# The fourth score bank of a step behind the query projection, its mask behind the low halves, its exponentials behind the query copy

## The chip, the cores and the metric

One core of one Trainium2 chip runs one launch. The metric is the device time of the launch in microseconds (us), the median of several runs. Durations inside the kernel come from one profiled execution, whose clock starts at the span's start. The engines are PE (TensorE, matmuls), DVE (VectorE), ACT (ScalarE), POOL (GpSimd) and SP (SyncE, which here only issues DMAs). Each works through its own list of instructions in order, and they meet only at semaphores.

## What is computed

The reference is one transformer layer over 4 x 512 rows of width 512: a layer norm, causal attention with 32 query heads and 8 key and value heads of width 128, and a mixture of 8 experts of which 2 are taken per row. Cut to what matters here:

```python
q = (hidden_states @ w_q).reshape(B, S, Hkv, g, D)
scores = jnp.einsum('bqhgd,bkhd->bhgqk', q, k) * scale
scores = jnp.where(causal, scores, -jnp.inf)
probs = jax.nn.softmax(scores.astype(jnp.float32), axis=-1)
attn = jnp.einsum('bhgqk,bkhd->bqhgd', probs, v)
return attn.reshape(B, S, Hq * D) @ w_o          # attention
y = jnp.take_along_axis(relu(x @ W_e + b_e), top_idx)   # experts, mean of two
out = x + attention(xn) + experts(xn)
```

## The kernel before

Every product of 32-bit accuracy is made from 16-bit halves: each operand is split into a high and a low half, and three matmuls (high by high, high by low, low by high) add up in one bank of PSUM. So most results take two engines: ACT copies the high half out of PSUM, and DVE subtracts it from the bank to get the low half.

Up to about 329 us the kernel makes keys and values and runs the experts. Then comes the attention loop that the change touches. There are 32 iterations (8 key heads by 4 batches) of 4 steps, 128 in all, and step m handles one tile of 128 query rows (32 positions of each of 4 heads, four times over). The tile number is i = m % 4 (in the last iteration the tiles come in the order 2, 3, 1, 0). Because of the causal mask the width grows with the tile: four chunks of 32(4i+1) to 32(4i+4) keys. In tile 0 all four chunks share one score bank, in tile 1 they take two banks, and in tiles 2 and 3 each chunk has a bank of its own (`FILLS`, L52). There are three score banks, filled in turn, so the fourth bank of tiles 2 and 3 is the first one over again, and PE may fill it only when DVE has masked the first (`s_masked`, L1533).

Each engine runs a loop over n = -7 to 131 (DVE to 132) and in one pass works on several steps at once, a software pipeline whose order is written out by hand:

- PE, pass n (L1576): the scores of step n+2 (`fill_scores`), one query product of 12 matmuls (`fill_q`, head n+7), the product of probabilities and values of step n-1 (`fill_o`, tile `att`), and the output product of step n-3 (`fill_out`, 12 matmuls). Query and output products take turns in three banks (gen0, gen1, outb), so `fill_out` waits for `q_ready`: DVE must have taken the low half of the query product of the pass before. `fill_o` waits for the transposed probabilities (`pt_ready`).
- DVE, pass n (L1297): add the mask to the score banks of step n+2 and find the row maxima (`mask_rows`, L1235), negate them (L1241), in some passes the small scale work below, then `q_low` (L1248), `o_low` (L1253), `add_out` (L1266), `p_low` of step n+1 (L1275 to L1289, seven instructions) and last the reciprocals of the row sums of step n+2 (`inverse_sums`, L1295), which wait for the exponentials of that step.
- ACT, pass n (L865): the four exponentials of step n+2 (`exps`, L832), which wait for the negated maxima, the high half of the query product (`q_high`, L841), of the attention product (`o_high`, L846), and the high half of the probabilities (`p_high`, L860), which waits for the reciprocals.
- SP turns the probabilities of a step by a DMA transpose as soon as `p_low` is done. POOL splits weights and adds the rows of the experts. In most passes with such an addition it is released by `add_out` of that pass.

Once in 16 passes each (7 times each in all) the next group's query and output weights get their scale. The DVE takes maxima (`group_max`, L1166) in passes 2, 3, 10 and 11 of 16, PE turns a column in passes 4 and 12 and spreads it in 5 and 13, and DVE works the scales out of it in passes 6 and 14, whose step has tile 0: `group_q_scales` ends at L1177 and `group_o_scales` at L1183. Since the spread column lies in the bank that `fill_o` will write, PE's `fill_o` of passes 6 and 14 waits for those scales (`a_scaled`).

Of the kernel before, what the change touches and what calls it, by code (L numbers as in the profile page):

```python
# [24 lines left out]
def attention_moe(nc, x, w_q, w_k, w_v, w_o, w_gate, b_gate, w_e, b_e, out):  # L25
# [8 lines left out]
    QT = S // P  # L34
# [26 lines left out]
    FIRST_FILL = [0]  # L61
# [5 lines left out]

    PR_AT = [sum(width(c) for c in range(CT * i)) for i in range(QT + 1)]
    PS_AT = [CT * P * i * (i + 1) // 2 for i in range(QT + 1)]

    def fill_number(m, u):
        return FIRST_FILL[m] + u
# [20 lines left out]
    with ctx:  # L93
# [142 lines left out]
        def q_bank(qi):  # L236
            return work[2 * qi % 3]
# [90 lines left out]
        def q_turn(n):  # L328

            return n + 7 if 0 <= n + 7 < STEPS else None  # L330
# [3 lines left out]
        def is_step(m):  # L334
            return 0 <= m < STEPS
# [349 lines left out]
        def _(act):  # L685
# [152 lines left out]
            def q_high(qi):  # L838
                it, r = qi // R, qi % R
                act.wait_ge(q_filled, qi + 1)  # L840
                act.activation(qT[:, it % 2, HI, :, r, :], q_bank(qi)[:, :].rearrange("p (c q) -> p c q", q=CH),  # L841
                               ACT.Copy).then_inc(q_hi, 1)

# [19 lines left out]
                last.then_inc(p_hi, 1)  # L863

            for n in range(FIRST_STEP, LAST_STEP + 1):  # L865
                if is_step(n + 2):
                    exps(n + 2)
                if q_turn(n) is not None:
                    q_high(q_turn(n))
                if is_step(n - 1):  # L870
                    o_high(n - 1)
                if is_step(n + 2):
                    p_high(n + 2)
                g, at = next_group(n)
                if at in (Q_SCALE, Q_SCALE + 1):
                    for r in range(2):
                        group_q_hi(g, 2 * (at - Q_SCALE) + r)
                if at in (O_SCALE, O_SCALE + 1):
                    for r in range(2):
                        group_o_hi(g, 2 * (at - O_SCALE) + r)  # L880

        @block.vector
        def _(dve):
# [334 lines left out]
                if i in (27, 28, 29, 30):  # L1218
                    first_o_lo(i - 27)

            def mask_rows(m):
                it, i = m // QT, tile_of(m)
                if m == QT - 1:
                    for r in range(RING):
                        dve.wait_ge(y_stored[r], 16 * len(range(r, NS, RING)))
                if it:
                    dve.wait_ge(p_split, QT * (it - 1) + i + 1)
                for u, chunks in enumerate(FILLS[i]):
                    f = fill_number(m, u)
                    dve.wait_ge(s_filled, f + 1)  # L1230
                    at = 0
                    for c in chunks:
                        w = width(CT * i + c)
                        a = sum(width(CT * i + d) for d in range(c))
                        ins = dve.tensor_tensor_reduce(pr[i][:, a:a + w], sco[score_bank(f)][:, at:at + w],  # L1235
                                                       causal[:, S - w:S], 1.0, LOWEST, ALU.add, ALU.max,
                                                       rowmax[:, i, c:c + 1])
                        at += w
                    ins.then_inc(s_masked, 1)
                dve.wait_ge(s_masked, FIRST_FILL[m + 1])  # L1240
                dve.tensor_scalar(negmax[:, i, :], rowmax[:, i, :],  # L1241
                                  neg_score_scale[:, (it // B) % 2:(it // B) % 2 + 1], None,
                                  ALU.mult).then_inc(bias_ready, 1)
# [7 lines left out]
            def o_low(m):  # L1251
                dve.wait_ge(o_hi, m + 1)
                dve.tensor_tensor(oT[:, m % QT, LO].rearrange("p r (c q) -> p c r q", c=CT),  # L1253
                                  att[m % 2][:, :].rearrange("p (c r q) -> p c r q", c=CT, r=R),
                                  oT[:, m % QT, HI].rearrange("p r (c q) -> p c r q", c=CT),
                                  ALU.subtract).then_inc(o_ready, 1)
# [38 lines left out]
                dve.reciprocal(rinv[:, i, :], rowsum[:, i, :]).then_inc(rinv_done, 1)  # L1295

            for n in range(FIRST_STEP, LAST_STEP + 2):  # L1297
                if is_step(n + 2):
                    mask_rows(n + 2)
                g, at = next_group(n)  # L1300
                if at in (Q_TURN + 1, O_TURN + 1):
                    spread_reduce(for_q(g) if at == Q_TURN + 1 else for_o(g), att[(n - 1) % 2])
                if at == Q_SCALE:
                    group_q_scales(g, att[(n - 1) % 2])
                if at == O_SCALE:
                    group_o_scales(g, att[(n - 1) % 2])
                if q_turn(n - 1) is not None:
                    q_low(q_turn(n - 1))
                if is_step(n - 2):
                    o_low(n - 2)  # L1310
                if is_step(n - 4):
                    add_out(n - 4)
                if is_step(n + 1):
                    p_low(n + 1)
                if is_step(n + 2):
                    inverse_sums(n + 2)
                if at == Q_MAX - 1:
                    group_max(g, WQ[g], 0, 0)
                if at == O_MAX - 1:
                    group_max(g, WO[g], 1, 0)  # L1320
                if at == Q_MAX:
                    group_max(g, WQ[g], 0, 1)
                    spread_mask(for_q(g))
                if at == O_MAX:
                    group_max(g, WO[g], 1, 1)
                    spread_mask(for_o(g))

        @block.tensor
        def _(pe):
# [190 lines left out]
                                              lambda c, k=k: xt[:, c, k, b * S:(b + 1) * S]) for k in range(KT)]  # L1520
                         ).then_inc(q_filled, 1)

            def fill_scores(m):
                it, i = m // QT, tile_of(m)
                if m % QT == 0:
                    pe.wait_ge(q_ready, R * (it + 1))
                    pe.wait_ge(k_loaded[it % 2], 16 * (it // 2 + 1))
                if m == 0:
                    pe.wait_ge(y_out, NS)
                for u, chunks in enumerate(FILLS[i]):  # L1530
                    f = fill_number(m, u)
                    if f >= 3:
                        pe.wait_ge(s_masked, f - 2)  # L1533
                    at = 0
                    for c in chunks:
                        w = width(CT * i + c)
                        ins = products(sco[score_bank(f)][:, at:at + w],
                                       [(lambda a: qT[:, it % 2, a, CT * i + c].rearrange("p r q -> p (r q)"),
                                         lambda k: kT[it % 2][:, k, 0:w])])
                        at += w  # L1540
                    ins.then_inc(s_filled, 1)
# [33 lines left out]

            for n in range(FIRST_STEP, LAST_STEP + 1):  # L1576
                if is_step(n + 2):
                    fill_scores(n + 2)
                if q_turn(n) is not None:
                    fill_q(q_turn(n))  # L1580
                g, at = next_group(n)
                if is_step(n - 1):
                    if at == Q_TURN + 1:
# [43 lines left out]
```

## Time and profile before

| | us |
|---|---|
| median of 3 runs | 1368.33 (1367.27 to 1368.34) |
| the profiled execution | 1367.37 |
| its span | 1365.5 |
| PE busy | 1345.2, 99% of the span |
| DVE busy | 1033.2, 76% |
| ACT busy | 861.2, 63% |
| idle of PE in front of score matmuls, released by a row maximum of DVE | 5.5, in 7 places |

A timeline row gives the start, the length, the engine, the line and what was written from what, with the number of instructions merged into it. Matmuls overlap their neighbours: a row of twelve lasts 2.75 us, and the next one starts 2.59 us after it did. The chain view gives those starts without the overlap. "sco" rows are scores, "gen" or "outb" from "xt" is the query product, "att" the product with the values, "gen" or "outb" from high_half and low_half the output product.

### The profile page before, as it was taken

The page shows a single profiled execution, that of the slowest core. Times are in us where ns is not written, and L with a number is a line of the kernel's source. Part 1 is how long each engine was busy: PE and PEld are TensorE (multiplying, and loading weights), DVE is VectorE, ACT ScalarE, POOL GpSimd, SP SyncE. Part 2 cuts the span into 40 slices and gives each one's busy share as a digit, 9 for nine tenths or more (in the row PEclk, how much of TensorE's full clock was granted, in tenths as well). Part 3 has the DMA queues.
Part 4 walks back from the last instruction along what each step waited for, and adds up shares of the span by engine and source line. Part 5 has one row for each costly group of instructions (what it writes and reads, how often), then busy time and mean ns, then how long its engine had stood idle before and what let it go on. Part 6 is the DMA issues. An engine that isn't in the chain of part 4 may idle for free.

```text
span 1365.5 us, 23573 instructions
## 1 busy us (share of the span) xinstructions
PE 1345.2 (99%) x7881; PEld 690.5 (51%) x7881; DVE 1033.2 (76%) x3068; ACT 861.2 (63%) x2063; POOL 343.0 (25%) x309
## 2 busy tenths in 40 slices
PE   8999999999999999999999999999999999999998
PEld 3554445554455555554555455554555555555544
DVE  7678633334889878898879897879778787887775
ACT  5562535555776767676766767666767676767673
POOL 3155623321042503151214232232303030303000
PEclk9999999999999999999999999999999999999999
DMA  7885356652667666575657575657565555655568
GB/s 248 264 283 185 101 167 212 201 172 58 139 136 142 143 130 133 117 165 120 149 107 158 122 161 99 156 101 161 107 147 111 120 115 121 130 118 100 112 110 216
DMA packets 428118, 199.22 MB, mean 146 GB/s; under 512 B 369184, under 2 KB 385568, under 8 KB 427872
## 3 DMA queue, kind: packets, MB, share of 16 engines
q1 hardware_dynamic: 422320, 179.11, 56.6%
q0 software_dynamic: 5680, 18.62, 4.7%
q8 instruction: 65, 1.06, 0.3%
q14 instruction: 53, 0.43, 0.1%
HBM read 78.40 MB, written 35.39 MB: 83 GB/s over the span
## 4 chain that ended last, share of the span: by engine, by line
PE 86%; DVE 10%; DMA 2%; ACT 1%; issue 1%; SPq 0%; DVEq 0%
PE gen L1334 29%; PE sco L1334 22%; PE outb L1334 14%; PE att L1558 12%; PE sco L1363 4%; DVE low_half L1275 3%; DVE high_half L1235 2%; PE gen L1363 2%; DMA low_half<-low_half 1%; DVE half_max L1166 1%; PE att L1423 1%; DVE acc L1266 1%; DVE low_half L1253 1%; DVE low_half L1248 1%; DMA high_half<-in_L_attn_w_v_dram 1%; ACT high_half L832 1%
## 5 line engine op out<-in xcount | busy, mean ns | idle before, releaser
L832 ACT ACTIVATE high_half<-high_half,negmax,score_scale 128x160 f32<-128x160 f32 (+15 forms) x512 | 307.2, 601 | 192.7 <-DVE negmax L1241 192.6
L1235 DVE CUSTOM_DVE_ANT_0 high_half<-sco,causal 128x160 f32<-128x160 f32 (+15 forms) x512 | 197.7, 438 | 156.5 <-PE sco L1334 155.8
L860 ACT ACTIVATE low_half<-high_half,rinv 128x160 f16<-128x160 f32 (+15 forms) x512 | 224.7, 510 | 101.7 <-DVE rinv L1295 100.0
L1275 DVE SCALAR_TENSOR_TENSOR low_half<-high_half,rinv,low_half 128x32 f16<-128x32 f32 (+12 forms) x608 | 276.5, 520 | 0.0
L1334 PE MATMUL gen<-xt,high_half 128*128 128x512 f16 x1116 | 255.9, 379 | 0.0
L541 POOL TENSOR_SCALAR high_half<-high_half,cscale 128x512 f32<-128x512 f32 x64 | 100.1, 1564 | 554.2 <-ACT high_half L804 282.0
L1334 PE MATMUL gen<-high_half,low_half 128*128 128x512 f16 x1020 | 233.9, 379 | 0.5 <-issue 0.5
L1558 PE MATMUL att<-low_half,high_half 128*128 128x512 f16 (+2 forms) x1344 | 208.6, 303 | 2.8 <-DMA low_half<-low_half 2.8
L1334 PE MATMUL sco<-high_half,low_half 128*128 128x32 f16 (+15 forms) x1536 | 201.6, 279 | 5.6 <-DVE rowmax L1235 5.5
L1558 PEld LDWEIGHTS att<-low_half,high_half 128*128 128x128 f16 x1344 | 125.8, 98 | 105.7 <-DMA low_half<-low_half 4.2
L1334 PEld LDWEIGHTS gen<-xt,high_half 128*128 128x128 f16 x1116 | 108.1, 98 | 118.8
L1334 PEld LDWEIGHTS sco<-high_half,low_half 128*128 128x128 f16 x1536 | 121.0, 98 | 79.9 <-DVE rowmax L1235 13.6
L1334 PEld LDWEIGHTS gen<-high_half,low_half 128*128 128x128 f16 x1020 | 96.3, 98 | 101.1 <-issue 0.6
L1334 PE MATMUL outb<-high_half,low_half 128*128 128x512 f16 x516 | 118.4, 379 | 1.2 <-DVE low_half L1248 1.2
L1334 PE MATMUL outb<-xt,high_half 128*128 128x512 f16 x516 | 118.4, 379 | 0.0
L1334 PE MATMUL sco<-low_half,high_half 128*128 x468 | 107.2, 379 | 0.7 <-issue 0.7
L832 ACT ACTIVATION_READ_ACCUMULATOR high_half<-high_half,negmax,score_scale 128x1 f32 x512 | 95.5, 187 | 0.0
L846 ACT ACTIVATE low_half<-att 128x512 f16<-128x512 f32 x128 | 75.2, 588 | 31.9 <-PE att L1558 30.7
L1253 DVE TENSOR_TENSOR low_half<-att,low_half 128x512 f16<-128x512 f32 x128 | 87.1, 680 | 3.6 <-ACT low_half L846 3.6
L1159 DVE SCALAR_TENSOR_TENSOR high_half<-sco,cundo,high_half 128x512 f32<-128x512 f32 x39 | 29.3, 751 | 76.2 <-PE sco L1334 71.5
L1334 PEld LDWEIGHTS outb<-xt,high_half 128*128 128x128 f16 x516 | 50.1, 98 | 55.0
L544 POOL TENSOR_TENSOR high_half<-high_half 128x512 f16<-128x512 f32 x64 | 74.4, 1163 | 5.3
(159 smaller groups left out, 1434.8 us busy)
## 6 DMA issues: line engine op xcount, KB each, us to landing
yrows<-high_half SPq DMA_DIRECT2D x39, 256.0 KB, 2.8
vrows<-high_half SPq DMA_DIRECT2D x32, 256.0 KB, 3.3
krows<-high_half SPq DMA_DIRECT2D x32, 256.0 KB, 2.2
high_half<-in_L_attn_w_q_dram SPq DMA_DIRECT2D x32, 256.0 KB, 3.6
high_half<-krows SPq DMA_DIRECT2D x32, 256.0 KB, 3.2
high_half<-vrows SPq DMA_DIRECT2D x32, 256.0 KB, 3.4
high_half<-in_L_attn_w_o_dram SPq DMA_DIRECT2D x32, 256.0 KB, 3.5
low_half<-in_L_ffn_W_e_dram SPq DMA_DIRECT2D x6, 1024.0 KB, 7.4
```

The costliest lines, as they stand in the source:

```text
L541: pool.tensor_scalar(src, src, cscale[:, col:col + 1], None, ALU.mult).then_inc(pool_chain, 1)
L544: pool.tensor_tensor(low, src, high, ALU.subtract).then_inc(ready, 1)
L832: last = act.activation(row, row, ACT.Exp, bias=negmax[:, i, c:c + 1], scale=score_scale[:, (it // B) % 2:(it // B) % 2 + 1], accum_out=ro ...
L846: act.activation(oT[:, m % QT, HI].rearrange("p r (c q) -> p c r q", c=CT), att[m % 2][:, :].rearrange("p (c r q) -> p c r q", c=CT, r=R), ...
L860: last = act.activation(ps_split[i][:, HI, c, 0:w], pr[i][:, at:at + w], ACT.Copy, scale=rinv[:, i, c:c + 1])
L1159: dve.scalar_tensor_tensor(out=y[:, i % RING, :], in0=ybank[i % RING][:, :], scalar=cundo[:, bass.ds(e + WE[0], 1)], in1=be[:, bass.ds(e, ...
L1235: ins = dve.tensor_tensor_reduce(pr[i][:, a:a + w], sco[score_bank(f)][:, at:at + w], causal[:, S - w:S], 1.0, LOWEST, ALU.add, ALU.max, r ...
L1253: dve.tensor_tensor(oT[:, m % QT, LO].rearrange("p r (c q) -> p c r q", c=CT), att[m % 2][:, :].rearrange("p (c r q) -> p c r q", c=CT, r= ...
L1275: return dve.scalar_tensor_tensor(out=dst, in0=pr[i][:, at + src:at + src + n], scalar=rinv[:, i, c:c + 1], in1=p[:, HI, c, src:src + n], ...
L1334: ins = pe.matmul(dst, stat(a), mov(b), start=(i == 0 and m == 0), stop=(i == n - 1 and m == len(PARTS) - 1))
L1363: ins = pe.matmul(bank[:, :], xt[:, x, k, t0:t0 + P], wv[half][:, k, y, :], start=(k == 0 and m == 0), stop=(k == KT - 1 and m == len(PART ...
L1558: ins = pe.matmul(bank[:, c0 * P:c1 * P], v, p, start=(n == 0), stop=(n >= len(passes) - 4), skip_group_check=True)
```

## The change

In steps with tile 2 or 3 the fourth score bank (`banks_behind`) is handled later than the first three (`banks_ahead`). PE fills it behind the query product. DVE masks it, and then negates the maxima, behind `q_low` and `o_low`. ACT makes the four exponentials of such a step behind `q_high`. Since PE still reads the old queries for the fourth bank when the query product of the iteration after next is there, `q_high` of that iteration's first head gets a wait for the scores. Steps with tile 0 or 1 stay as they are.

```diff
+    def banks_ahead(m):
+        return range(min(3, len(FILLS[tile_of(m)])))
+
+    def banks_behind(m):
+        return range(3, len(FILLS[tile_of(m)]))
...
             def q_high(qi):
                 it, r = qi // R, qi % R
                 act.wait_ge(q_filled, qi + 1)
+                if it >= 2 and r == 0:
+                    act.wait_ge(s_filled, FIRST_FILL[QT * (it - 1)])
...
             for n in range(FIRST_STEP, LAST_STEP + 1):
-                if is_step(n + 2):
+                late = is_step(n + 2) and len(banks_behind(n + 2)) > 0
+                if is_step(n + 2) and not late:
                     exps(n + 2)
                 if q_turn(n) is not None:
                     q_high(q_turn(n))
+                if late:
+                    exps(n + 2)
...
             for n in range(FIRST_STEP, LAST_STEP + 2):
+                late = is_step(n + 2) and len(banks_behind(n + 2)) > 0
                 if is_step(n + 2):
-                    mask_rows(n + 2)
+                    mask_rows(n + 2, banks_ahead(n + 2))
+                if is_step(n + 2) and not late:
+                    negate_maxima(n + 2)
...
                 if is_step(n - 2):
                     o_low(n - 2)
+                if late:
+                    mask_rows(n + 2, banks_behind(n + 2))
+                    negate_maxima(n + 2)
...
             for n in range(FIRST_STEP, LAST_STEP + 1):
                 if is_step(n + 2):
-                    fill_scores(n + 2)
+                    fill_scores(n + 2, banks_ahead(n + 2))
                 if q_turn(n) is not None:
                     fill_q(q_turn(n))
+                if is_step(n + 2):
+                    fill_scores(n + 2, banks_behind(n + 2))
```

PE's list in pass 5 of 16 (a step with tile 3), before. The names are tiles, the last number is the width, and what a row waits for stands in brackets:

```order
L1334 MATMUL sco<-high_half,low_half 128x480 [waits s_masked]
L1334 MATMUL sco<-high_half,low_half 128x480 x2
L1334 MATMUL sco<-high_half,low_half 128x512 [waits s_masked]
L1334 MATMUL sco<-high_half,low_half 128x512 x2
L1334 MATMUL gen<-xt,high_half 128x512 [waits out_added]
L1334 MATMUL gen<-xt,high_half 128x512 x11
L1558 MATMUL att<-low_half,high_half 128x256 [waits v_stacked1,v_loaded1,o_ready,pt_ready0,a_diag]
```

The same place with the change:

```order
L1356 MATMUL sco<-high_half,low_half 128x480 [waits s_masked]
L1356 MATMUL sco<-high_half,low_half 128x480 x2
L1356 MATMUL gen<-xt,high_half 128x512 [waits out_added]
L1356 MATMUL gen<-xt,high_half 128x512 x11
L1356 MATMUL sco<-high_half,low_half 128x512 [waits s_masked]
L1356 MATMUL sco<-high_half,low_half 128x512 x2
L1581 MATMUL att<-low_half,high_half 128x256 [waits v_stacked1,v_loaded1,o_ready,pt_ready0,a_diag]
```

The twelve matmuls of the query product now stand between the third score bank and the fourth.

DVE's list of such a pass (here pass 13 of 16), before; ISA rows are masks with their row maxima:

```order
L1235 ISA high_half,rowmax<-sco,causal 128x480 [waits s_filled]
L1235 ISA rowmax 128x1
L1235 ISA high_half,rowmax<-sco,causal 128x512 [waits s_filled]
L1235 ISA rowmax 128x1
L1241 TENSOR_SCALAR negmax<-rowmax,neg_score_scale 128x4 [waits s_masked]
L903 TENSOR_REDUCE amx<-att 1x1 [waits a_turned]
L904 TENSOR_SCALAR diag<-identb,amx 128x1 [waits dve_chain]
L1248 TENSOR_TENSOR low_half<-outb,low_half 128x16x32 [waits q_hi]
L1253 TENSOR_TENSOR low_half<-att,low_half 128x4x4x32 [waits o_hi]
L1266 SCALAR_TENSOR_TENSOR acc<-gen,out_scale,acc 128x512 [waits out_filled]
```

And with the change:

```order
L1248 ISA high_half,rowmax<-sco,causal 128x480 [waits s_filled]
L1248 ISA rowmax 128x1
L915 TENSOR_REDUCE amx<-att 1x1 [waits a_turned]
L916 TENSOR_SCALAR diag<-identb,amx 128x1 [waits dve_chain]
L1264 TENSOR_TENSOR low_half<-outb,low_half 128x16x32 [waits q_hi]
L1269 TENSOR_TENSOR low_half<-att,low_half 128x4x4x32 [waits o_hi]
L1248 ISA high_half,rowmax<-sco,causal 128x512 [waits s_filled,p_split]
L1248 ISA rowmax 128x1
L1257 TENSOR_SCALAR negmax<-rowmax,neg_score_scale 128x4 [waits s_masked]
L1282 SCALAR_TENSOR_TENSOR acc<-gen,out_scale,acc 128x512 [waits out_filled]
```

The fourth mask and the negation moved behind the two low halves, while `add_out`, `p_low` and the reciprocals still follow them.

## Rows read from the trace of the kernel before

**Rows 1.** The page, busy time: engine, us, share of span, instructions.

```profile
PE 1345.2 (99%) x7881; PEld 690.5 (51%) x7881; DVE 1033.2 (76%) x3068; ACT 861.2 (63%) x2063; POOL 343.0 (25%) x309
```

**Rows 2.** Chain that ended last, 700 to 900 us: start us, us, what.

```profile
784.35 1.71 PE sco L1334 x12
786.06 2.59 PE gen L1334 x12
...
881.14 1.88 PE sco L1334 x12
```

**Rows 3.** Timeline, PE 744 to 759 and 418 to 427.5 us, DVE 743 to 756.

```profile
750.25 1.39 PE L1334 MATMUL sco<-high_half,low_half 128*128 128x288 f16 x9
752.95 0.66 PE L1334 MATMUL sco<-high_half,low_half 128*128 128x384 f16 x3 [1.31 <-DVE rowmax L1235]
...
421.65 2.75 PE L1334 MATMUL gen<-high_half,low_half 128*128 128x512 f16 x12
...
426.81 0.66 PE L1334 MATMUL sco<-high_half,low_half 128*128 128x384 f16 x3 [1.18 <-DVE rowmax L1235]
...
752.81 0.08 DVE L1235 DVE_READ_ACCUMULATOR2_ANT rowmax<- 128x1 f32 x1
```

**Rows 4.** PE in the timeline, 761 to 774 us, passes 5 and 6.

```profile
761.30 2.52 PE L1334 MATMUL sco<-high_half,low_half 128*128 128x416 f16 x12
...
769.37 0.62 PE L1334 MATMUL sco<-high_half,low_half 128*128 128x32 f16 x12
...
772.41 1.31 PE L1558 MATMUL att<-low_half,high_half 128*128 128x512 f16 x9
```

**Rows 5.** DVE in the timeline of the same stretch.

```profile
763.87 0.69 DVE L1235 CUSTOM_DVE_ANT_0 high_half<-sco,causal 128x512 f32<-128x512 f32 x1
...
764.60 0.23 DVE L1241 TENSOR_SCALAR negmax<-rowmax,neg_score_scale 128x4 f32<-128x4 f32 x1
...
767.03 0.17 DVE L1280 COPY low_half<-low_half 128x32 f16<-128x32 f16 x1
...
769.23 0.17 DVE L1295 RECIPROCAL rinv<-rowsum 128x4 f32<-128x4 f32 x1
770.13 0.19 DVE L1235 CUSTOM_DVE_ANT_0 high_half<-sco,causal 128x32 f32<-128x32 f32 x1 [0.73 <-PE sco L1334]
...
771.93 0.15 DVE L1177 TENSOR_SCALAR neg_score_scale<-score_scale 128x1 f32<-128x1 f32 x1
```

**Rows 6.** ACT in the timeline of the same stretch.

```profile
764.87 0.73 ACT L832 ACTIVATE high_half<-high_half,negmax,score_scale 128x416 f32<-128x416 f32 x1 [3.23 <-DVE negmax L1241]
...
767.82 0.19 ACT L832 ACTIVATION_READ_ACCUMULATOR high_half<-high_half,negmax,score_scale 128x1 f32 x1
```

**Rows 7.** DVE and PE in the timeline, pass 14 of 16, 703 to 709 us.

```profile
705.57 0.21 DVE L1183 TENSOR_SCALAR out_scale<-cpow 128x1 f32<-128x1 f32 x1
...
706.30 1.30 PE L1558 MATMUL att<-low_half,high_half 128*128 128x512 f16 x9
```

**Rows 8.** DVE and POOL in the timeline, 405 to 422 us.

```profile
406.83 3.54 DVE L1275 SCALAR_TENSOR_TENSOR low_half<-high_half,rinv,low_half 128x256 f16<-128x256 f32 x5
...
419.74 0.69 DVE L1248 TENSOR_TENSOR low_half<-gen,low_half 128x512 f16<-128x512 f32 x1
...
408.17 1.28 POOL L634 TENSOR_TENSOR acc<-acc,high_half 128x512 f32<-128x512 f32 x1
```

**Rows 9.** PE and DVE in the timeline, opening of the loop, 335 to 360 us.

```profile
335.34 1.39 PE L1334 MATMUL sco<-high_half,low_half 128*128 128x288 f16 x9
...
337.60 0.55 DVE L1235 CUSTOM_DVE_ANT_0 high_half<-sco,causal 128x384 f32<-128x384 f32 x1
...
341.21 0.18 DVE L1295 RECIPROCAL rinv<-rowsum 128x4 f32<-128x4 f32 x1 [0.52 <-ACT high_half L832]
...
355.85 0.69 DVE L1248 TENSOR_TENSOR low_half<-gen,low_half 128x512 f16<-128x512 f32 x1
```

**Rows 10.** DVE in the timeline, last iteration, 1312 to 1326 us.

```profile
1319.25 0.17 DVE L1295 RECIPROCAL rinv<-rowsum 128x4 f32<-128x4 f32 x1
```

More of the change, by code:

```diff
@@ L1219, in _, with mask_rows @@
                     first_o_lo(i - 27)
-            def mask_rows(m):
+            def mask_rows(m, banks):
                 it, i = m // QT, tile_of(m)
@@ L1227, in mask_rows @@
                     dve.wait_ge(p_split, QT * (it - 1) + i + 1)
-                for u, chunks in enumerate(FILLS[i]):
+                for u in banks:
+                    chunks = FILLS[i][u]
                     f = fill_number(m, u)
@@ L1239, in mask_rows, with negate_maxima @@
                     ins.then_inc(s_masked, 1)
+            def negate_maxima(m):
+                it, i = m // QT, tile_of(m)
                 dve.wait_ge(s_masked, FIRST_FILL[m + 1])
@@ L1521, in fill_q, with fill_scores @@
                          ).then_inc(q_filled, 1)
-            def fill_scores(m):
+            def fill_scores(m, banks):
                 it, i = m // QT, tile_of(m)
@@ L1529, in fill_scores @@
                     pe.wait_ge(y_out, NS)
-                for u, chunks in enumerate(FILLS[i]):
+                for u in banks:
+                    chunks = FILLS[i][u]
                     f = fill_number(m, u)
```

## The prediction

> **What bounds the kernel now.** I read the busy times first: PE is busy for 99% of the span [rows 1], so little more can be won than its gaps. The view of PE's waits then names the one kind of gap at which the change aims: a score bank that waits for a row maximum (5.5 us in 7 places, in the table above). Last I read the timeline pass by pass around those gaps and around a pass that has none, because the question is who stands next in line when the fourth bank moves.
>
> An undisturbed pass is read from the chain. Scores of tile 2 take 1.71 us for 1344 columns, 1.27 ns each, so those of tile 3 take 2.36 us for 1856; a query product takes 2.59 us [rows 2]. So the first three banks take 1.22 us (tile 2) or 1.71 us (tile 3), and the fourth 0.49 or 0.65 us.
>
> **What the change takes away.** At 752.95 us the fourth bank starts 2.70 us after the first instead of 1.22: 1.48 us lost. At 426.81 us the lost time is 1.35 us [rows 3], two more like it are at 622 and 948 us, and two steps take 1.88 instead of 1.71 us (the one at 881 us in [rows 2], one at 555 us), 0.17 each. All are tile 2, four of them behind passes in which DVE ran late. With 2.59 us of query product in between, the first mask is done in time: **1.48 + 3 x 1.35 + 2 x 0.17 = 5.9 us gained.** The remaining small gaps lie in the opening, which I cost below. PE does the same matmuls in the same number, so nothing else shrinks.
>
> **What it adds on PE, through DVE and ACT.** The last score bank of tile 3 used to be full 2.52 us after the pass's first score matmul, T = 761.30 [rows 4]. Now it is full at T + 1.71 + 2.59 + 0.65 + 0.16 (the overlap, 2.52 - 2.36) = T + 5.11. DVE starts a mask 0.14 us after the bank is full (769.37 + 0.62 against 770.13), which gives T + 5.25 [rows 4, 5]. DVE is then free, since masks, `q_low` and `o_low` end near T + 3.7. From that mask to the negation are 0.73 us (763.87 to 764.60) [rows 5], from there to the first exponential 0.27 us, and the four exponentials end 3.14 us after their start (764.87 to 768.01) [rows 6]: T + 5.98, T + 6.25, T + 9.39. The reciprocals wait for them, and start about T + 9.43.
>
> Before, they started at T + 7.93 (769.23), behind `p_low`, whose 2.20 us from 767.03 now end at about T + 9.0: behind `o_low` follow the fourth mask, the negation and 0.66 us of `add_out`. So the exponentials are the later of the two. The next mask (tile 0) follows 0.1 us behind the reciprocals, at T + 9.53; before, it started at T + 8.83, released by PE [rows 5]. **DVE enters every pass with tile 0 about 0.70 us late.** In most passes nobody minds, since `q_low` there ends 1.8 us ahead of the output product that needs it. In passes 6 and 14 of 16, though, `fill_o` waits for the scales. The last query scale ends at 772.08 us, and `fill_o` starts at 772.41 [rows 4, 5]: 0.33 us to spare. For the output scale it is 706.30 - 705.78 = 0.52 us [rows 7]. PE starts some 0.06 us after a release (the row maximum for the stall at 752.95 ends at 752.89) [rows 3]. The new wait is 0.70 + 0.06 - 0.33 = 0.43 us, and 0.24 us, 7 times each: **4.7 us lost.** `q_low` behind the scales is late by the same 0.70 us with 0.87 us to spare, which just holds.
>
> In tile 2 the same sum gives reciprocals at about T + 8.2, and the next scores come at T + 9.33, so nothing is passed on. The query copy's new wait costs ACT 0.65 us, and the exponentials behind it wait for the mask anyway. SP and POOL keep their order. The transposes start at most 1.5 us later, with 2 us or more to spare.
>
> **Passes with an addition of expert rows.** At 406.83 us the five long instructions of `p_low` take 3.54 us rather than some 2.1, while POOL adds at 408.17 us [rows 8]. Then `p_low` is the later one and not the exponentials: it starts at T + 6.78 and ends near T + 10.4. Before, it started at T + 5.28 (767.03 is T + 5.73, of which 0.45 are the reduction that pass 5 has in addition), so all behind it comes 1.5 us late. Four chains (m = 11, 35, 51, 75) run like this without slack through tile 0 into tile 1. There `q_low` ends at 420.43 us and the output product starts at 421.65 [rows 3, 8], 1.22 us to spare. Each loses 1.5 + 0.06 - 1.22 = 0.34 us, one of them 0.47: **1.5 us lost.** These are the chains whose tile 2 had the long gaps; the fourth bank comes just in time there (0.07 us to spare by the same sum).
>
> What the Trainium skill says here, in "SBUF — State Buffer", section "Who interferes with whom", and in its part on the two sides of SBUF: DVE and GpSimd take one pair of ports in turn, each for a whole instruction. That agrees with the longer `p_low` beside the addition [rows 8]. By the row an addition costs `p_low` 1.4 us, by the rule up to the 1.28 us of one addition and whatever else POOL has in hand; the sum here goes by the row. The third rival below is the case that the two meet elsewhere.
>
> **The opening.** There DVE and ACT are the pace, and not PE: at 341.21 us the reciprocals waited for the exponentials [rows 9]. In step 2 the fourth bank is now full at 335.34 + 1.22 + 2.59 + 0.49 + 0.16 = 339.80, masked from 339.95 instead of 337.60 us: 2.35 us late, all the way to the reciprocals. In step 3 the fourth mask stands behind `q_low` and adds 0.66 us. From step 4 on `p_high` is the longest way, and 2.65 us remain. `q_low` at 355.85 us, for which the first output product waited, comes 2.65 us later [rows 9]. A gap of 0.38 us behind it goes. **2.3 us lost.**
>
> **The end.** In the last iteration DVE is the chain. In step 123 the exponentials start 1.2 us later, and the reciprocals (1319.25 us) [rows 10] come 0.4 us later. The transposes behind them are passed through to PE: **0.45 us lost.**
>
> **Sum.** -5.9 + 4.7 + 1.5 + 2.3 + 0.45 = +3.05 us. The profiled execution took 1367.37 us, 0.96 below the median, so the changed kernel would profile at 1370.4 and have a median of 1368.33 + 3.05 = 1371.4 us. Bounds: each 0.1 us in the lateness of tile 0 makes 14 x 0.1 = 1.4 us, and I trust it to 0.1; opening and contended chains are good to 0.5 each. That gives +1.4 to +5 us, 1369.7 to 1373.3.
>
> **The rivals.**
> 1. *The scales come in time.* If DVE enters tile 0 less than 0.3 us late (the exponentials start sooner or overlap more than I take), the 4.7 us vanish: -1.6 us, 1366.7. Against it: each link was measured in the same pass, and the profile repeats to 0.01 us from group to group. 15%.
> 2. *Only the gaps go.* The opening and the contended chains cost nothing either, since DVE uses the time in which it now waits for the fourth bank: 1368.33 - 5.9 - about 0.7 in the opening = 1361.7. For it: DVE is busy for only 76% [rows 1]. Against it: the reciprocals wait for the exponentials already at 341.21 [rows 9], and there no slack of DVE helps. 7%.
> 3. *Additions and splits meet `p_low` of tile 3 in the scale passes.* It decides from the point where `p_low` takes more than 9.43 - 6.78 = 2.65 us there; it takes 2.20 now. At 3.6 us, as in [rows 8], the mask of tile 0 is 1.7 us late, and each such pass loses 1.4 us instead of 0.43. POOL's work is moved by 0.7 us in those groups. With 3 to 4 of the 14 hit, 3.5 us more: 1374.9. 18%.
>
> My forecast has 60%.
>
> **How the numbers follow.** A measurement of this kernel can tell about 0.2%, 2.7 us, from no change. The forecast's range lies about two thirds above +2.7 us and one third below, so slower is 0.6 x 0.65 + 0.18 = 0.57; within is 0.21 + 0.14 of rival 1 = 0.35; faster 0.08. For 8 in 10 the range takes the forecast's, rival 3 and the upper part of rival 1: 1366.9 to 1374.9 us.
>
> **What would show it.** Right: no PE idle before the fourth bank of tile 2 in the middle of the loop; 14 new gaps in front of `att` matmuls of 0.2 to 0.45 us, released by L1189 or L1195 of the changed code; the mask of tile 0 starting behind the reciprocals, and these behind ACT; the first output product near 359.3 us. Wrong: a mask of tile 0 still released by PE at T + 8.83; a gap somewhere else on PE, such as at the query product or for a transpose; or fourth banks that still wait.

## The result and the profile after

| | before | after |
|---|---|---|
| median | 1369.9 us (8 runs, 1367.27 to 1372.12) | 1374.21 us (8 runs, 1373.04 to 1376.57) |
| ratio | | 1.0038, 95% interval 1.0027 to 1.0049 |
| the profiled execution, its span | 1367.37, 1365.5 | 1375.04, 1373.2 |

The changed kernel is slower, by some 4 to 5 us. The two profiled executions differ by 7.7 us, and 3.0 of these lie ahead of the loop, where the code is the same: the first score matmul starts at 328.63 us before and at 331.64 us after. 2.5 of the 3.0 us arise in one place, where PE idled 0.8 us longer and then worked at the lower of its two clocks, which took 1.7 us more (after first, then before):

```profile
214.34 4.45 PE L1356 MATMUL sco<-low_half,high_half 128*128 x12 [0.65 <-issue]
...
213.01 2.76 PE L1334 MATMUL sco<-low_half,high_half 128*128 x12 [0.65 <-issue]
```

So I compare from the first score matmul to the end of the span: 1036.87 us before, 1041.55 us after, **4.68 us more**. The forecast had 3.05.

PE's waits in the profile after, from the loop's start to the end (what PE waited for: us in total, times, longest us):

```profile
PE att L1581 <- issue: 4.9, 14, 0.4
PE att L1581 <- DMA low_half<-low_half: 3.6, 3, 1.7
PE gen L1356 <- issue: 1.9, 3, 1.4
PE sco L1356 <- DVE rowmax L1248: 1.5, 2, 1.3
```

Before there were 5.5 us in 7 places behind a row maximum. Now there are two such places, one in the opening and a new one in the last iteration (1328.18 us, 1.29 us idle). The first line is new as well: 14 places in front of an `att` matmul. This view counts idle time only, and so leaves out the 0.16 us by which matmuls usually overlap; in the starts of the matmuls the gaps are that much longer.

PE in the timeline after, at a place that had a gap in [rows 3] (before, 752.95 us) and around passes 5 and 6 of 16 ([rows 4] before):

```profile
756.55 1.39 PE L1356 MATMUL sco<-high_half,low_half 128*128 128x288 f16 x9
757.77 2.75 PE L1356 MATMUL gen<-xt,high_half 128*128 128x512 f16 x12
760.36 0.65 PE L1356 MATMUL sco<-high_half,low_half 128*128 128x384 f16 x3
...
766.12 1.88 PE L1356 MATMUL sco<-high_half,low_half 128*128 128x416 f16 x9
767.83 2.75 PE L1356 MATMUL gen<-xt,high_half 128*128 128x512 f16 x12
770.42 0.81 PE L1356 MATMUL sco<-high_half,low_half 128*128 128x512 f16 x3
771.07 0.66 PE L1581 MATMUL att<-low_half,high_half 128*128 128x256 f16 x6
...
774.64 2.75 PE L1356 MATMUL outb<-xt,high_half 128*128 128x512 f16 x12
777.84 1.30 PE L1581 MATMUL att<-low_half,high_half 128*128 128x512 f16 x9 [0.44 <-issue]
```

The fourth bank of tile 2 now starts 2.59 us after the query product, with no idle time. All six gaps of that kind in the middle of the loop are gone. But from 774.64 to 777.84 us are 3.20 us, where a query product takes 2.59: a new gap of 0.61 us. There are seven of 0.60 (query scale) and seven of 0.42 (output scale; the last is 0.52), 7.2 us together.

DVE in the same stretch ([rows 5] before), with T = 766.12 us, the pass's first score matmul:

```profile
771.38 0.69 DVE L1248 CUSTOM_DVE_ANT_0 high_half<-sco,causal 128x512 f32<-128x512 f32 x1 [1.05 <-PE sco L1356]
...
772.12 0.23 DVE L1257 TENSOR_SCALAR negmax<-rowmax,neg_score_scale 128x4 f32<-128x4 f32 x1
...
773.08 2.13 DVE L1291 SCALAR_TENSOR_TENSOR low_half<-high_half,rinv,low_half 128x256 f16<-128x256 f32 x5
775.55 0.18 DVE L1311 RECIPROCAL rinv<-rowsum 128x4 f32<-128x4 f32 x1 [0.35 <-ACT high_half L839]
775.67 0.19 DVE L1248 CUSTOM_DVE_ANT_0 high_half<-sco,causal 128x32 f32<-128x32 f32 x1
...
777.47 0.15 DVE L1189 TENSOR_SCALAR neg_score_scale<-score_scale 128x1 f32<-128x1 f32 x1
```

And ACT, whose last reduction ends at 775.52 us, where the reciprocals wait ([rows 6] before):

```profile
772.38 0.73 ACT L839 ACTIVATE high_half<-high_half,negmax,score_scale 128x416 f32<-128x416 f32 x1 [0.45 <-DVE negmax L1257]
...
775.33 0.19 ACT L839 ACTIVATION_READ_ACCUMULATOR high_half<-high_half,negmax,score_scale 128x1 f32 x1
```

From T on: the fourth mask at 5.26, the negation at 6.00, the first exponential at 6.26, the reciprocals at 9.43, the mask of tile 0 at 9.55 us. The forecast had 5.25, 5.98, 6.25, 9.43 and 9.53. DVE enters tile 0 0.72 us late. The last scale ends at 777.62 us, and `fill_o` starts **0.22 us** later, at 777.84. The forecast allowed 0.06.

### The profile page after: what moved, and what is told of

It is laid out like the page before. It is cut to its first block, busy times and chain, and to the rows that moved or that the text cites. A ratio compares the mean times of both kernels' runs of the same rounds, so it can differ in the third digit from the quotient of the medians.

```text
span 1373.2 us, 23699 instructions
## 1 busy us (share of the span) xinstructions
PE 1347.8 (98%) x7881; PEld 691.9 (50%) x7881; DVE 1026.1 (75%) x3068; ACT 857.6 (62%) x2063; POOL 342.6 (25%) x309
## 4 chain that ended last, share of the span: by engine, by line
PE 92%; DVE 4%; DMA 2%; issue 1%; ACT 0%; SPq 0%; DVEq 0%
PE gen L1356 32%; PE sco L1356 24%; PE outb L1356 15%; PE att L1581 13%; PE sco L1385 4%; PE gen L1385 2%; DVE low_half L1291 1%; DMA low_half<-low_half 1%; DVE high_half L1248 1%; PE att L1445 1%; DMA yrows<-high_half 1%; DMA high_half<-in_L_attn_w_v_dram 1%; PE att L1401 0%; PE outb L1445 0%; ACT high_half L839 0%
## 5 line engine op out<-in xcount | busy, mean ns | idle before, releaser
L1291 DVE SCALAR_TENSOR_TENSOR low_half<-high_half,rinv,low_half 128x32 f16<-128x32 f32 (+12 forms) x608 | 284.5, 533 | 0.0
L1356 PE MATMUL sco<-high_half,low_half 128*128 128x32 f16 (+15 forms) x1536 | 210.0, 279 | 2.0 <-DVE rowmax L1248 1.5
L850 ACT ACTIVATE low_half<-gen 128x512 f16<-128x512 f32 x85 | 49.8, 586 | 122.1 <-PE gen L1356 63.9
```

The lines of the kernel that those rows point to most:

```text
L1291: return dve.scalar_tensor_tensor(out=dst, in0=pr[i][:, at + src:at + src + n], scalar=rinv[:, i, c:c + 1], in1=p[:, HI, c, src:src + n], ...
L1356: ins = pe.matmul(dst, stat(a), mov(b), start=(i == 0 and m == 0), stop=(i == n - 1 and m == len(PARTS) - 1))
```

## The experiments

Two readings were to be told apart. In mine, the exponentials behind the fourth mask of tile 3 make DVE late in tile 0, the scales there are then late for `fill_o`, and the opening loses time of its own. In the rival, the scale gaps come from something else, such as DVE's work as a whole, or a queue of waits on PE; or the halves of the change act on one another, so that neither can be priced alone. Each kernel below is an edit of the changed one, and each but the last ran once. "Loop" is the time from the first score matmul to the end, against the kernel before (the changed kernel: +4.68).

### The scales ahead of the late mask

```diff
             for n in range(FIRST_STEP, LAST_STEP + 2):
+                g, at = next_group(n)
+                if at == Q_SCALE:
+                    group_q_scales(g, att[(n - 1) % 2])
+                if at == O_SCALE:
+                    group_o_scales(g, att[(n - 1) % 2])
                 late = is_step(n + 2) and len(banks_behind(n + 2)) > 0
...
-                if at == Q_SCALE:
-                    group_q_scales(g, att[(n - 1) % 2])
-                if at == O_SCALE:
-                    group_o_scales(g, att[(n - 1) % 2])
```

> The changed kernel, but DVE works out the scales of passes 6 and 14 of 16 ahead of the masks of tile 0 instead of behind the negation. Theory: the 14 gaps of 0.60 and 0.42 us in front of the attention product of those passes come from the scales alone, which end 0.72 us later than before because the reciprocals of the tile 3 step wait for exponentials that start behind the fourth mask. Moved forward by some 0.9 us, the scales end in time and the attention loop gets 7.2 us shorter (at most 0.3 us may come back, where the low half of the query copy is now just late for the output product). Rival: PE would wait there anyway, for the transposed probabilities or the low half of the attention product; then the gaps stay and the loop stays within 1 us of the changed kernel's.

1367.64 us, beside 1372.39 of the kernel before on the same chip. Loop -2.44, so 7.12 us less than the changed kernel. DVE in the timeline of that kernel:

```profile
772.22 0.18 DVE L1311 RECIPROCAL rinv<-rowsum 128x4 f32<-128x4 f32 x1 [0.35 <-ACT high_half L839]
...
773.17 0.15 DVE L1189 TENSOR_SCALAR neg_score_scale<-score_scale 128x1 f32<-128x1 f32 x1
773.29 0.19 DVE L1248 CUSTOM_DVE_ANT_0 high_half<-sco,causal 128x32 f32<-128x32 f32 x1
```

The reciprocals are as late as before, T + 9.43 with T = 762.79, and wait for ACT in the same way. The mask of tile 0 is even later, at T + 10.50, since the scales stand ahead of it. All 14 gaps are gone all the same, and nothing came in their place. So in these passes the late mask itself costs PE nothing; what cost 7 us was that the scales stood behind it.

### One wait moved behind the others

In the program, a matmul carries one wait itself, and its other waits stand in wait instructions of their own ahead of it, up to two in each. In the passes with scales the first matmul of `fill_o` has five: `pt_ready` and `a_scaled` (the scales) in a first wait instruction, `o_ready` and `k_loaded` in a second, `q_ready` on the matmul. This edit moves `a_scaled` behind the waits that `fill_o` writes out, and so into the second wait instruction. `q_ready` stays behind it, on the matmul.

```diff
-            def fill_o(m):
+            def fill_o(m, scaled=None):
...
                     pe.wait_ge(o_ready, m - 1)
+                if scaled:
+                    pe.wait_ge(a_scaled, scaled)
...
-                    if at == Q_SPREAD + 1:
-                        pe.wait_ge(a_scaled, for_q(g) + 1)
-                    if at == O_SPREAD + 1:
-                        pe.wait_ge(a_scaled, for_o(g) + 1)
-                    fill_o(n - 1)
+                    scaled = {Q_SPREAD + 1: for_q, O_SPREAD + 1: for_o}.get(at)
+                    fill_o(n - 1, scaled(g) + 1 if scaled else None)
```

> The changed kernel, but PE's wait for the scales stands behind its waits for the transposed probabilities and the low half in the same place, as the last one ahead of the matmul. In the changed kernel the matmul starts 0.22 us after the last scale ends, where the forecast took 0.06 us. Theory A: the waits queued behind the one released late cost PE time one after the other; with the late one last, the start comes 0.06 to 0.12 us after the scale and the 14 gaps shrink by 0.10 to 0.16 us each, 1.4 to 2.2 us in all. Theory B: 0.22 us is what PE needs to start again on a new product, whatever the order; then the gaps stay at 0.60 and 0.42 us.

1374.07 us (before beside it 1372.39), loop +3.72. PE and DVE in its timeline:

```profile
774.23 2.75 PE L1356 MATMUL outb<-xt,high_half 128*128 128x512 f16 x12
777.36 1.30 PE L1583 MATMUL att<-low_half,high_half 128*128 128x512 f16 x9 [0.38 <-DVE neg_score_scale L1189]
...
777.05 0.15 DVE L1189 TENSOR_SCALAR neg_score_scale<-score_scale 128x1 f32<-128x1 f32 x1
```

The gap is 0.54 instead of 0.60 us (0.35 instead of 0.42 for the output scale), and from the scale's end at 777.20 to the matmul are 0.16 us instead of 0.22. The order of the waits accounts for 0.06 us per gap, 0.8 to 0.9 in all, where theory A had 0.10 to 0.16 per gap: its direction was right, its size too large. 0.16 us remain with one wait instruction fewer in between. The profile now names the releaser, where "issue" stood before.

### Short exponentials in tile 3

```diff
                     row = pr[i][:, at:at + w]
+                    if i == 3:
+                        last = act.activation(row[:, w - CH:w], row[:, w - CH:w], ACT.Exp, bias=negmax[:, i, c:c + 1],
+                                              scale=score_scale[:, (it // B) % 2:(it // B) % 2 + 1])
+                        at += w
+                        continue
...
             link(dve.memset(amx[:, :], 0.0))
+            link(dve.memset(rowsum[:, 3, :], 1.0e6))
```

> The changed kernel, but the four exponentials of every tile 3 step cover 32 columns each and sum nothing, so that they take about 1.3 instead of 3.1 us; part of the probabilities is thus left out. Theory: the exponentials behind the fourth mask set when the reciprocals start (9.43 us after the first score matmul of the pass). Shortened, the low half of the probabilities is the later one, the reciprocals start at about 8.99 us and the mask of tile 0 at 9.08 instead of 9.55; the gaps in front of the attention product shrink from 0.60 to about 0.14 us and from 0.42 to 0, some 6 us less in the loop. Rival: it is DVE's own list, the fourth mask behind the two low halves, that makes tile 0 late; then the mask of tile 0 stays at 9.5 us and the gaps stay.

1365.82 us (before beside it 1372.39), loop -3.46. ACT, PE and DVE in the timeline, T = 761.08 us:

```profile
767.34 1.33 ACT L840 ACTIVATE high_half<-high_half,negmax,score_scale 128x32 f32<-128x32 f32 x4 [0.45 <-DVE negmax L1263]
...
769.59 2.75 PE L1362 MATMUL outb<-xt,high_half 128*128 128x512 f16 x12
...
770.16 0.16 DVE L1254 CUSTOM_DVE_ANT_0 high_half<-sco,causal 128x32 f32<-128x32 f32 x1
...
771.91 0.15 DVE L1195 TENSOR_SCALAR neg_score_scale<-score_scale 128x1 f32<-128x1 f32 x1
```

The four exponentials take 1.33 us instead of 3.14. The mask of tile 0 comes at T + 9.08, 0.25 us late instead of 0.72, with the fourth mask as late as in the changed kernel. `fill_o` starts at 772.28 us, 2.69 us after the query product, so 0.10 us of the query-scale gaps remain, and those of the output scale are gone. The link from the exponentials to the gaps holds. The loop is 8.1 us shorter than the changed kernel's, where some 6 were expected: 6.5 come from the scale gaps, 1.2 from the opening and 0.4 from the last iteration, which the expectation had left out. Here too the matmul starts 0.22 us after the last scale's end (772.06).

### The two halves apart

Only tile 2 with a late bank, and only tile 3:

```diff
+    def first_banks(m):
+        return 3 if tile_of(m) == 2 else 4      # the other kernel: == 3
+
     def banks_ahead(m):
-        return range(min(3, len(FILLS[tile_of(m)])))
+        return range(min(first_banks(m), len(FILLS[tile_of(m)])))
```

(`banks_behind` starts from the same number.)

> The change in steps with tile 2 alone; tile 3 keeps the old order on all engines. Theory: the 5.9 us of waiting for row maxima in the middle of the loop all belong to tile 2, and all new gaps there (scales 7.2 us, low half of the query copy 1.6 us) come from tile 3. The loop should be 5.9 us shorter than before but for the opening, where step 2 still comes 2.35 us late and the old order of step 3 hides nothing of it: some 2.0 us lost, 3.9 us shorter in sum. Rival: the fourth bank of tile 2 needs the looser chain that tile 3 gives too, and new gaps come up in tile 2's own pass; then less than 2 us are won.

Tile 2 alone: 1365.26 us (before beside it 1372.39), loop -3.34. From step 8 to the last iteration it gains 5.34 us, 0.5 less than the 5.9 expected, and the reason comes out in the last run below. None of the scale gaps is there, and none in the contended chains: both come from tile 3. The opening costs 2.37 us up to step 8, where some 2.0 were expected. There one row stands out, and the granted clock behind it. PE's timeline, then the view by stretches of time (stretch: its length, busy time and count of each engine, PEclk, DMA share, GB/s):

```profile
345.62 1.46 PE L1359 MATMUL sco<-high_half,low_half 128*128 128x512 f16 x3 [2.82 <-DVE rowmax L1251]
346.87 3.75 PE L1359 MATMUL gen<-xt,high_half 128*128 128x512 f16 x12
350.46 0.66 PE L1584 MATMUL att<-low_half,high_half 128*128 128x256 f16 x6
```

```profile
338.00:342.60 4.60, 4.60 (x25) 2.14 (x22) 3.01 (x15) 2.67 (x8) 0.00 (x0) 1.00 0.30 57
342.60:345.60 3.00, 0.20 (x1) 0.00 (x0) 1.85 (x7) 2.75 (x10) 0.00 (x0) 0.98 0.26 52
345.60:349.00 3.40, 3.38 (x9) 1.21 (x10) 2.93 (x11) 2.21 (x6) 0.00 (x0) 0.52 1.07 236
```

PE waited 2.8 us for a row maximum, and then worked at the lower of its two clocks: three matmuls of 512 columns took 1.25 us from start to start, 417 ns each, against 0.65 us, 217 ns each, at 770.42 us in the profile after. With the query product (3.59 instead of 2.59 us) that cost 1.6 us.

> The change in steps with tile 3 alone; tile 2 keeps the old order, so its fourth bank still waits for the first mask. Theory: nothing is won, the 14 gaps at the scales (7.2 us) and the four at the low half of the query copy (1.6 us) come as in the changed kernel, and the four long waits of tile 2 grow by what DVE is later there less what PE is later, from 1.4 to about 2.5 us each, since DVE comes 1.5 us late out of tile 3: 4 to 5 us more. The loop ends 13 to 15 us later than before. Rival: the two halves of the change do not touch each other; then it is 7.2 + 1.6 us and the opening, 9 to 10 us.

Tile 3 alone: 1394.49 us, beside a median of 1369.92 (13 runs) before; loop +22.32, where 13 to 15 were expected: missed by 8. The direction and the place were right. All 14 scale gaps are there as in the changed kernel, and the waits in front of tile 2's fourth bank grow from 1.35 to 2.4 us, because DVE now comes to it out of a late tile 0 and tile 1. The rest is the clock. PE in the timeline and by stretches:

```profile
435.46 0.87 PE L1359 MATMUL sco<-high_half,low_half 128*128 128x384 f16 x3 [2.26 <-DVE rowmax L1251]
436.12 4.27 PE L1359 MATMUL outb<-xt,high_half 128*128 128x512 f16 x12
440.23 2.60 PE L1584 MATMUL att<-low_half,high_half 128*128 128x512 f16 x15
```

```profile
435.40:439.50 4.10, 4.04 (x12) 1.67 (x13) 3.95 (x14) 2.27 (x7) 0.18 (x1) 0.58 0.62 93
...
770.90:775.00 4.10, 4.03 (x20) 1.95 (x21) 4.06 (x17) 2.45 (x7) 0.37 (x1) 1.00 0.40 88
...
636.00:640.00 4.00, 3.94 (x13) 1.67 (x14) 3.96 (x15) 2.37 (x7) 0.28 (x1) 0.65 0.28 63
...
970.40:974.50 4.10, 4.00 (x13) 1.64 (x14) 4.06 (x15) 2.42 (x7) 0.53 (x1) 0.65 0.45 94
```

Three of the four long waits are followed by the low clock and one is not (770.9 us, after a wait of the same length). Each of the three costs 4.77 - 3.08 = 1.7 us from 435.46 to 440.23 and its like, 5.1 in all. With the waits themselves (+5.8 over before), the scale gaps (7.2), the contended chains (1.6), the opening (1.7) and the end (0.9) that makes the 22.3 us.

So the halves do act on one another, and this run's own rival, 9 to 10 us, is out: apart they make -3.3 and +22.3, together +4.7. Tile 3's late bank lengthens exactly the waits that tile 2's late bank takes away.

### Without the opening

```diff
+    def first_banks(m):
+        return 3 if m >= QT else 4              # the other kernel: tile_of(m) == 2 and m >= QT
```

> The changed kernel with the old order in the first four steps. Theory: the opening costs 2.0 us because DVE and ACT set the pace there and the fourth mask waits for the query product. Up to step 8 the loop should then run as before (within 0.1 us), and end 2.0 us earlier than the changed kernel, 2.7 us behind the kernel before; the 14 gaps at the scales and the four at the low half of the query copy stay. Rival: the opening's loss is only passed on and comes back in the first group; then step 24 stands as late as in the changed kernel.

1370.95 us, beside the same median of 1369.92; loop +2.55, 2.13 us less than the changed kernel. Up to step 6 there is no difference from before; at step 8 it is 0.39 us ahead, since the gap in front of tile 2's fourth bank is gone there (the same within 0.1 was expected). Step 24 stands 2.35 us earlier than in the changed kernel, so the rival is out. The opening costs 2.0 to 2.1 us, and the 14 scale gaps and four of 0.4 us stay; one of the 14 is 0.35 us longer here.

> The change in steps with tile 2 alone, and only from step 4 on; the first four steps and tile 3 keep the old order. If opening and tile 3 are the two places where the change loses, this version only wins: 5.3 to 5.9 us of the middle of the loop (5.3 is what tile 2 alone won there in the run before, from step 8 on) and some 0.4 us at the end, with an opening as before. That is a ratio of 0.9957 or so to the kernel before. Rival: the gaps of the opening move on into the first full passes; then it stays above 0.998.

Tile 2 alone, and only from the second iteration on: median **1365.06 us** (9 runs, 1362.73 to 1366.26) against 1369.92 before (13 runs), ratio **0.997, 95% interval 0.996 to 0.9979**. It is faster than both kernels. Loop -6.14: 0.39 in the opening, 5.34 from step 8 to the last iteration, 0.41 in that. The forecast's first term is 5.9, of which four new gaps of 0.10 to 0.15 us in front of tile 3's fourth bank take back 0.5. The expected ratio of 0.9957 lies just below the interval: the median fell by 4.9 us, the loop of the profiled execution by 6.1. The rival (above 0.998) is out. PE in its timeline, where [rows 3] had the gap of 1.48 us:

```profile
750.14 2.75 PE L1359 MATMUL gen<-xt,high_half 128*128 128x512 f16 x12
752.73 0.65 PE L1359 MATMUL sco<-high_half,low_half 128*128 128x384 f16 x3
```

## Where the prediction was right and where not

| term | forecast us | measured us |
|---|---|---|
| gaps of tile 2 gone | -5.9 | -5.87 |
| 14 scale gaps | +4.7 | +7.2 |
| four contended chains | +1.5 | +1.61 |
| opening | +2.3 | +1.98 |
| last iteration | +0.45 | -0.15 |
| sum | +3.05 | +4.8 (the loop as a whole: +4.68) |

The measured median of 1374.21 us lies in the wide range of 1366.9 to 1374.9, but outside the forecast's own bounds of 1369.7 to 1373.3 and 2.8 us above the 1371.4 predicted. 1.6 us of that are the kernel before, whose median is 1369.9 here and was 1368.33 in the prediction; the change itself is +4.3 us in the medians and +4.68 in the loop, against 3.05. **The step that failed is the size of the scale gaps**: "PE starts some 0.06 us after a release", taken from one stall behind a row maximum in [rows 3], "the new wait is 0.70 + 0.06 - 0.33 = 0.43 us, and 0.24 us". Measured are 0.72 + 0.22 - 0.33 = 0.61 and 0.72 + 0.22 - 0.52 = 0.42 us. The lateness and the slack were right to 0.02 us. The start after the release was 0.22 us, and 14 times 0.16 us is 2.2 of the 2.5 us by which the term was short; the rest is the 0.02 of lateness, 14 times, and the one longer gap. The bounds held only a 0.1 us error of the lateness (14 x 0.1 = 1.4 us), and none of the start after a release, which enters 14 times just the same.

What sets the time from a release to the matmul shows when such rows are put beside the place of the wait in the program. PE and DVE after, with the output product of a contended chain, the opening, and the last iteration; then an output product of the kernel before:

```profile
427.66 2.75 PE L1356 MATMUL gen<-high_half,low_half 128*128 128x512 f16 x12 [0.27 <-DVE low_half L1264]
...
349.06 0.63 PE L1356 MATMUL sco<-high_half,low_half 128*128 128x32 f16 x12 [0.41 <-DVE low_half L1264]
...
1328.18 0.65 PE L1356 MATMUL sco<-high_half,low_half 128*128 128x384 f16 x3 [1.29 <-DVE rowmax L1248]
```

```profile
426.83 0.69 DVE L1264 TENSOR_TENSOR low_half<-gen,low_half 128x512 f16<-128x512 f32 x1
...
348.32 0.69 DVE L1264 TENSOR_TENSOR low_half<-outb,low_half 128x512 f16<-128x512 f32 x1
...
1327.95 0.08 DVE L1248 DVE_READ_ACCUMULATOR2_ANT rowmax<- 128x1 f32 x1
```

```profile
1316.02 2.75 PE L1334 MATMUL outb<-high_half,low_half 128*128 128x512 f16 x12 [1.25 <-DVE low_half L1248]
...
1315.19 0.69 DVE L1248 TENSOR_TENSOR low_half<-outb,low_half 128x512 f16<-128x512 f32 x1
```

| where the wait stands that is released last | from the end on DVE to the matmul, us | rows |
|---|---|---|
| on the matmul itself | 0.05 to 0.07 | 752.95 before, 349.06 after |
| on the wait instruction just ahead of it | 0.14 to 0.16 | 1316.02 before; 427.66 and 1328.18 after; 777.36 with the wait moved |
| on the wait instruction before that | 0.21 to 0.22 | the 14 scale gaps |

The same line of DVE releases the matmuls at 427.66 and at 349.06, and a row maximum releases those at 752.95 and at 1328.18, so neither the releasing instruction nor the kind of matmul makes the difference; the place of the wait goes with it each time. The run with the wait moved is the one experiment on it (0.22 to 0.16). One thing stays open: where `q_ready` shares its wait instruction with `wo_ready` (356.64 before; 362.01, 623.32 and 753.96 after) the time is 0.10 us and not 0.14. The forecast had read its 0.06 from a wait that the matmul carries itself, and used it for one that stands two wait instructions ahead. The row at 1316.02 in the trace before could have warned of it.

The other steps, one by one:

- **The gain** came as worked out, and tile 2 alone from the second iteration shows it by itself (5.34 us, with 0.5 us of small gaps beside it).
- **The chain of tile 3** (fourth mask, negation, exponentials, reciprocals, next mask) was met to 0.02 us at each link. Short exponentials took most of the lateness away, scales ahead of the mask took its price away.
- **The contended chains** lost 0.37 to 0.43 us each, against 0.34 (one of them 0.47). `p_low` beside an addition still takes 3.54 us, as in [rows 8]:

```profile
413.92 3.54 DVE L1291 SCALAR_TENSOR_TENSOR low_half<-high_half,rinv,low_half 128x256 f16<-128x256 f32 x5
```

- **The opening** lost 1.98 us. The first output product after starts at 362.01 us, 30.37 us after the loop's start, where before it was 28.01 (356.64 - 328.63): 2.36 us later, 0.3 less than the 2.65 forecast. The gap of 0.38 behind it went as forecast.
- **The end** gained 0.15 us instead of losing 0.45. I had followed one reciprocal of DVE to PE. But the query products run out ahead of the last iteration, so in its tile 2 nothing stands between the third bank and the fourth: PE waits there for a row maximum again (1.29 us idle at 1328.18), while the wait for `q_low` shrinks from 1.25 us idle (1316.02 before) to 0.31 (1322.92), and the waits for transposes shift as well. I didn't follow these.
- **Rival 1** (the scales come in time) is out: all 14 were late. **Rival 2** (only the gaps go) is out for the change as made, and for the reason given against it: reciprocals wait for the exponentials, and the slack of DVE doesn't help. It is nearly what tile 2 alone does from the second iteration on, since no late bank of tile 3 is in its way. **Rival 3** (an addition of POOL meets `p_low` in the scale passes) gave a time, 1374.9, near the measured one, but not by its mechanism: `p_low` takes 2.13 us in the scale pass shown, the reciprocals wait there for ACT, and the gaps are equal, 0.60 and 0.42 us, rather than three or four long ones.

## What to carry to other kernels

Where a change shifts an engine's work by a few tenths of a microsecond, list everything with less slack than that behind it, small work above all: here six tiny instructions for a scale, not the large ones, cost more than the change gained, and placed ahead of the shifted mask they cost nothing. A price that enters a sum 14 times needs several rows: of the time from a release to the start of the waiting engine take rows whose wait stands in the same place of the program as the one to be priced, and where there are none, keep the upper end of the others in the bounds. And try the parts of a change apart, since one half (tile 2) held all the gain and the other (tile 3) nearly all the cost.

## What was unexpected of the hardware

- After waits of 2.4 to 3.0 us, PE's granted clock fell to the lower level (1.2 GHz instead of 2.4) for the work that followed: 0.52, 0.58, 0.65 and 0.65 in the stretches above, with matmuls of 512 columns 417 ns apart instead of 217. The Trainium skill, "TensorE: Matmul & The Clock Gate", section "Wait — 56ns, not 53.3ns?", gives 426.7 and 215.7 ns for these two levels, and the rows are within 3% of them. It did not follow in each case: of two waits of 2.48 us in the kernel with tile 3 alone, the one that ended at 636 us was followed by the low clock and the one that ended at 771 us was not. In the loop of the kernels before and after (waits up to 1.85 us) the clock stayed at 1.00. But shorter waits are not safe: at 212 to 214 us, ahead of the loop, PE idled twice in short order. After 1.38 and 0.65 us in the changed kernel the clock was low (0.60 from 214.3 to 218.6 us; the twelve matmuls at 214.34 took 1.7 us more), and after 1.74 and 0.65 us in the kernel with tile 2 alone it was not. So the length of a wait does not tell by itself. A price of 1.6 to 1.7 us comes on top of such a wait.
- From a release on DVE to the start of a matmul the runs show 0.05 to 0.07 us where the matmul carries the wait itself, mostly 0.14 to 0.16 us where a wait instruction ahead of it does, and 0.21 to 0.22 us where a second wait instruction comes between.
